# Layer 3 self-attention: scores computed a second time with keys in rows, in place of transposed exponentials

### What is the reference?

```python
q, k = gelu(rope(x @ wqr + bqr)), gelu(rope(x @ wkr + bkr))   # heads of width 8
v = gelu(x @ wkv + bkv) @ wv + bv
scores = einsum('bhqd,bhkd->bhqk', q, k) / sqrt(8)
scores = where(causal, -inf, scores)
out = softmax(scores, axis=-1) @ v                            # then @ wo + bo
```

### Which lines change?

The scores are computed twice. A "max" round has queries on the partitions as before and only feeds the maximum. A "turned" round has keys on the partitions, and its exponential is the operand of the weighted sum as it stands, so the transposes and the copies of their results go. There the maximum differs from column to column and can't be a bias: VectorE's negated maxima of a pair of heads (128 x 4 tiles x 2 heads) are split into three bf16 parts by four GpSimd operations, PE turns them into rows, ScalarE copies the rows, and PE adds them to the turned scores by a matmul with three rows of ones for each head. A round now holds both heads of a pair in two banks (1,024, 1,024 or 512 columns, three rounds for a pair, 24 in all), in a ring of three pairs of banks that both kinds of round share. In each step PE makes the turned round of five steps before, then the max round. Stacks of four pairs are made on PE instead of two. The mask is added by PE in both kinds. In PE's order the two halves of the batch are now finished first, then second, instead of the reverse. Some semaphores elsewhere are merged.

```diff
...
-        for hg in range(16 // HEADS4):
-            for i in range(NT) if hg == 0 else reversed(range(NT)):
-                n = 2 if i < 2 else 1
-                order = [HEADS4 * hg + h for h in (0, 2, 1, 3)]
-                L1A_UNITS += [(i, order[h:h + n]) for h in range(0, HEADS4, n)]
-                L1A_GROUPS.append((hg, i, range(len(L1A_UNITS) - HEADS4 // n, len(L1A_UNITS))))
-        L1A_GROUP_OF = [g for g, (_, _, units) in enumerate(L1A_GROUPS) for _ in units]
-        L1A_BATCHES = {NT * hg + NT - 1: (hg, range(NT)) for hg in range(16 // HEADS4 - 1)}
-        L1A_BATCHES[len(L1A_GROUPS) - NT // 2 - 1] = (16 // HEADS4 - 1, range(NT // 2, NT))
-        L1A_BATCHES[len(L1A_GROUPS) - 1] = (16 // HEADS4 - 1, range(NT // 2))
-        L1A_BATCH_AT = sorted(L1A_BATCHES)
...
+        PAIRS = 8
+        STRIPS = [[(3, 0)], [(2, 0), (0, 384)], [(1, 0)]]
+        ROUNDS = 3 * PAIRS
+        LAG, WEIGHTED_LAG = 5, 2
+        def l1a_len(n):
+            return P * (n + 1)
+        def round_len(r):
+            return sum(l1a_len(n) for n, _ in STRIPS[r % 3])
+        L1A_ORDER = []
+        for r in range(ROUNDS + LAG):
+            L1A_ORDER += [("turned", r - LAG)] if r >= LAG else []
+            L1A_ORDER += [("max", r)] if r < ROUNDS else []
+        def round_banks(kind, r):
+            at = 1024 * (L1A_ORDER.index((kind, r)) % 3)
+            return psum[:, at:at + 1024].rearrange("p (b k) -> p b k", b=2)
+        def round_free_pe(pe, kind, r):
+            at = L1A_ORDER.index((kind, r)) - 3
+            if at >= 0:
+                kind, r = L1A_ORDER[at]
+                pe.wait_ge(sig("l1a_negmax" if kind == "max" else "self_exp"), r + 1)
...
+        def weighted_step(m):
+            return 3 * (2 * (m // 3) + 1) + m % 3 + LAG + WEIGHTED_LAG
...
-        l1a_exp = [expd[0], expd[1], soft[0]]
-        l1a_turned = [probT[0], probT[1], soft[1]] + [joined[:, n, :] for n in (1, 2, 3)] + [wide_out[:, n, :] for n in (2, 3)]
...
+        def l1a_exp(n, x):
+            if n % 2:
+                v = (joined[:, 1:3, :].rearrange("p a t -> p (a t)"), wide_out[:, 2:4, :].rearrange("p a t -> p (a t)"), joined[:, 3, :])[x]
+            else:
+                v = big[:, 5632 + 1024 * x:5632 + 1024 * x + 2 * round_len(x)]
+            return v.rearrange("p (b t) -> p b t", b=2)
+        ones16 = sb("ones16", [P, P], BF16)
+        PARTS_AT = 64 + 3
+        max_parts = soft[0][:, 0:NT * P].bitcast(BF16)
+        max_rest = [sb(f"max_rest{i}", [P, NT, 2]) for i in range(2)]
+        negmax2 = [sb(f"negmax2_{i}", [P, NT, 2]) for i in range(2)]
+        def max_part(n, s):
+            return max_parts[:, NT * P * (n % 2):NT * P * (n % 2) + NT * P].rearrange("p (i b c) -> p i b c", i=NT, b=2)[:, :, :, s]
+        def max_lhsT(n, i):
+            at = NT * P * (n % 2) + P * i
+            return max_parts[:, at:at + PARTS_AT]
+        def max_rows(n):
+            return expd[0][:, 256 * (n % 2):256 * (n % 2) + 256].bitcast(BF16)
...
-        BY_SELECT = 2
+        BY_SELECT = 4
...
+            for step in range(weighted_step(3 * PAIRS // 2 - 1) + 3):
+                if step in STACK_STEPS:
+                    n = STACK_STEPS[step]
+                    pe.wait_ge(sig("l1a_stacked_" + stack_copier(n - 1 if n > 4 else 2)), (n + 1) // 2 if n > 4 else 2)
+                    l1a_stack_pe(pe, n)
+                for n in batches_at(step - 2):
+                    l1a_by_token_pe(pe, n)
+                if step % 3 == 1 and step >= 4 and (step - 4) // 3 < PAIRS:
+                    l1a_max_pe(pe, (step - 4) // 3)
+                if 0 <= step - LAG < ROUNDS:
+                    l1a_turned_pe(pe, step - LAG)
+                if step < ROUNDS:
+                    l1a_scores_pe(pe, step)
+                if 1 <= step <= 3:
+                    pe.wait_ge(sig("l1a_stacked_act"), 2)
+                    keep_clock_up(pe, 1, 7)
+                for m in range(3 * PAIRS // 2):
+                    if weighted_step(m) == step:
+                        l1a_weighted_pe(pe, m)
...
+        def l1a_scores_pe(pe, r):
+            n = r // 3
+            if n < BY_SELECT:
+                pe.wait_ge(sig("l1a_stacked_dve"), n + 1)
+                pe.wait_ge(sig("l1a_stacked_act"), n + 1)
+            else:
+                pe.wait_ge(sig("l1a_stacked_late"), STACKED_LATE)
+            round_free_pe(pe, "max", r)
+            banks, strips = round_banks("max", r), STRIPS[r % 3]
+            for i, at in strips:
+                for b in range(2):
+                    nc.tensor.matmul(banks[:, b, at:at + l1a_len(i)], stacks[1][half_rows(b), n, P * i:P * i + P],
+                                     stacks[0][half_rows(b), n, 0:l1a_len(i)], start=at == 0, stop=False, skip_group_check=True)
+            first, tiles = l1a_len(strips[0][0]) - P, len(strips)
+            for b in range(2):
+                mm = nc.tensor.matmul(banks[:, b, first:first + P * tiles].rearrange("p (t k) -> p t k", t=tiles), ident16[:, :],
+                                      hidden16[:, :].unsqueeze(1).broadcast_to([P, tiles, P]), start=False, stop=True, skip_group_check=True)
+            mm.then_inc(sig("self_scores"), 1)
+        def l1a_turned_pe(pe, r):
+            n = r // 3
+            round_free_pe(pe, "turned", r)
+            banks, strips = round_banks("turned", r), STRIPS[r % 3]
+            for i, at in strips:
+                k = NT - 1 - i
+                for b in range(2):
+                    nc.tensor.matmul(banks[:, b, at:at + l1a_len(i)], stacks[0][half_rows(b), n, P * k:P * k + P],
+                                     stacks[1][half_rows(b), n, P * k:T], start=at == 0, stop=False, skip_group_check=True)
+            for b in range(2):
+                own = banks[:, b, :].rearrange("p (t q) -> p t q", t=NT)[:, 0:3 * len(strips) - 2:3]
+                nc.tensor.matmul(own, hidden16[:, :], ident16[:, :].unsqueeze(1).broadcast_to([P, len(strips), P]),
+                                 start=False, stop=False, skip_group_check=True)
+            if r % 3 == 0:
+                pe.wait_ge(sig("l1a_max_kept"), n + 1)
+            for i, at in strips:
+                for b in range(2):
+                    mm = nc.tensor.matmul(banks[:, b, at:at + l1a_len(i)], ones16[half_rows(b, 3), :],
+                                          max_rows(n)[half_rows(b, 3), P * (NT - 1 - i):T], start=False, stop=True, skip_group_check=True)
+            mm.then_inc(sig("self_transposed"), 1)
+        def l1a_max_pe(pe, n):
+            pe.wait_ge(sig("l1a_max_parts"), 4 * n + 4)
+            if n == 0:
+                pe.wait_ge(sig("l1a_stacked_act"), 2)
+            else:
+                pe.wait_ge(sig("l1a_max_kept"), n)
+                done = [m for m in range(len(L1A_BATCHES)) if weighted_step(L1A_BATCHES[m][2] - 1) + 2 <= 3 * n + 4]
+                if done:
+                    pe.wait_ge(sig("self_divided"), len(done))
+            for i in range(NT):
+                mm = nc.tensor.matmul(bank[7][0:PARTS_AT, P * i:P * i + P], max_lhsT(n, i), ident16[:, :], start=True, stop=True)
+            mm.then_inc(sig("l1a_max_turned"), 1)
+        def l1a_weighted_pe(pe, m):
+            g, x = m // 3, m % 3
+            if m == 0:
+                pe.wait_ge(sig("self_v_kept"), 1)
+                pe.wait_ge(sig("l1a_stacked_act"), BY_SELECT)
+                pe.wait_ge(sig("l1a_stacked_dve"), BY_SELECT)
+            if x == 0 and g:
+                pe.wait_ge(sig("l1a_slots_kept"), g)
+            if x == 0 and g == PAIRS // 2 - 1:
+                pe.wait_ge(sig("self_divided"), g)
+                pe.wait_ge(sig("l1a_max_kept"), PAIRS)
+            pe.wait_ge(sig("self_exp"), 3 * (2 * g + 1) + x + 1)
+            for i, at in STRIPS[x]:
+                k = NT - 1 - i
+                for b, first, end in result_parts(g, k):
+                    for j in range(HEADS4):
+                        mm = nc.tensor.matmul(bank[b][SLOT * j:SLOT * j + SLOT, first:end], vals_self[:, k, l1a_head(HEADS4 * g + j), :],
+                                              l1a_exp(2 * g + j // 2, x)[:, j % 2, at + first - P * k:at + end - P * k],
+                                              start=k == 0, stop=k == NT - 1, skip_group_check=True)
+            mm.then_inc(sig("self_weighted"), 1)
...
-            for step in range(len(L1A_UNITS) + 6):
-                u = step
-                if u < len(L1A_UNITS):
-                    i, heads = L1A_UNITS[u]
-                    keys = P * (i + 1)
-                    act.wait_ge(sig("l1a_negmax"), u + 1)
-                    if u >= 3:
-                        act.wait_ge(sig("self_transposed"), u - 2)
-                    for n in range(len(heads)):
-                        ins = nc.scalar.activation(l1a_exp[u % 3][:, keys * n:keys * n + keys], bank[u % 3][:, keys * n:keys * n + keys],
-                                                   ACT.Exp, bias=negmax[u % 3][:, n:n + 1])
```

(143 more changed lines are left out.)

71 lines of the change are left out of this document (14 added, 57 removed).

### What did one profiled run look like?

How to read it: one execution, slowest core, us unless ns; L and a number is a source line. 1 busy time by engine, 2 the same in 40 slices (tenths; PEclk the granted TensorE clock), 3 DMA queues, 4 the chain that set the end, 5 groups by cost and what they waited for, 6 DMA issues and landing times.

```text
span 332.9 us, 5120 instructions; the slowest of 8 cores (325.4 to 332.9 us)
## 1 busy us (share of the span) xinstructions
PE 297.0 (89%) x1873; PEld 187.5 (56%) x1873; DVE 177.1 (53%) x387; ACT 165.6 (50%) x341; POOL 53.4 (16%) x79
## 2 busy tenths in 40 slices
PE   5978999999988889799999989988988898999887
PEld 2456987644446335365555558953454464556685
DVE  0635664286566677467877258616741216614452
ACT  1632643367442667356677436554663174533422
POOL 1600076803679500000000000000000000000000
PEclk9977999999999999679999999999999999999999
DMA  7996000000000028100000054000000000000000
GB/s 172 311 326 220 2 2 2 1 0 2 0 0 0 7 65 165 28 2 2 2 1 2 3 213 188 2 0 3 0 0 2 0 0 2 1 2 0 0 2 8
DMA packets 3440, 14.46 MB, mean 43 GB/s; under 512 B 792, under 2 KB 1496, under 8 KB 3032
## 3 DMA queue, kind: packets, MB, share of 16 engines
q1 hardware_dynamic: 3416, 14.14, 13.9%
HBM read 13.48 MB, written 0.66 MB: 42 GB/s over the span
## 4 chain that ended last, share of the span: by engine, by line
PE 53%; DVE 17%; ACT 10%; issue 8%; DMA 4%; SPq 3%; POOL 3%; DVEq 0%; ACTq 0%; POOLq 0%
PE psum L850 5%; PE psum L1412 4%; PE psum L786 3%; PE psum L218 3%; PE psum L1029 3%; POOL big L1151 3%; PE psum L1471 3%; PE psum L230 3%; PE psum L1399 2%; PE psum L799 2%; SPq L1272 2%; ACT squares L243 2%; PE psum L2172 2%; DMA big<-laid_out 2%; DMA w_sb<-in_weights 2%
## 5 line engine op out<-in xcount | busy, mean ns | idle before, releaser
L218 PE MATMUL psum<-ident 128*128 128x512 bf16 x188 | 49.7, 379 | 0.0
L1529 DVE TENSOR_REDUCE negmax<-psum 128x1 f32<-128x384 f32 (+3 forms) x48 | 28.5, 598 | 17.0 <-PE psum L1402 16.3
L1029 PE MATMUL psum<-x_pad,w_sb 128*128 128x512 f32 x64 | 29.3, 598 | 0.5 <-DVE big L1101 0.5
L1496 ACT ACTIVATE expd<-psum,negmax 128x384 f32<-128x384 f32 (+3 forms) x41 | 20.9, 541 | 16.1 <-DVE negmax L1529 16.1
L218 PEld LDWEIGHTS psum<-ident 128*128 128x128 bf16 x188 | 18.1, 99 | 15.9 <-issue 1.8
L896 DVE TENSOR_REDUCE smax<-psum 128x4 f32<-128x308 f32 x28 | 13.2, 473 | 14.3 <-PE psum L786 14.3
L1399 PE MATMUL psum<-big 64*128 64x128 bf16 (+3 forms) x64 | 17.9, 320 | 3.2 <-DMA big<-laid_out 2.4
L850 PE MATMUL psum<-vals,probT 128*128 128x27 f32 (+7 forms) x148 | 20.4, 276 | 0.0
L1412 PE MATMUL psum<-w_sb,expd 128*128 128x128 f32 x106 | 18.6, 293 | 1.8 <-ACT probT L929 0.5
L850 PEld LDWEIGHTS psum<-vals,probT 128*128 128x128 f32 (+1 forms) x148 | 18.4, 191 | 1.9 <-issue 1.8
L786 PE MATMUL psum<-kheads,qT 128*128 128x308 f32 (+1 forms) x72 | 19.2, 385 | 0.3
(11 more groups left out here) (383 smaller groups left out, 610.5 us busy)
## 6 DMA issues: line engine op xcount, KB each, us to landing
w_sb<-in_weights SPq DMA_DIRECT2D x1, 3264.0 KB, 11.5
w_sb<-in_weights SPq DMA_DIRECT2D x1, 2048.0 KB, 17.9
w_sb<-in_weights SPq DMA_DIRECT2D x1, 1104.0 KB, 20.5
w_sb<-in_weights SPq DMA_DIRECT2D x1, 896.0 KB, 9.6
w_sb<-in_weights SPq DMA_DIRECT2D x1, 832.0 KB, 22.7
big<-laid_out SPq DMA_DIRECT2D x8, 96.0 KB
w_sb<-in_weights SPq DMA_DIRECT2D x1, 720.0 KB, 23.9
w_sb<-in_weights SPq DMA_DIRECT2D x1, 704.0 KB, 11.3
```

Of the source, the lines that this page charges most:

```text
L218: nc.tensor.matmul(bank[b].rearrange("p (n c) -> p n c", n=4), ident16[:, :], ident16[:, :].unsqueeze(1).broadcast_to([P, 4, P]), start=Tr ...
L1029: nc.tensor.matmul(bank[n], w("l0f_w1", 512 * e + P * blk, 512 * e + P * blk + P), x_all, start=True, stop=True)\
L1496: ins = nc.scalar.activation(l1a_exp[u % 3][:, keys * n:keys * n + keys], bank[u % 3][:, keys * n:keys * n + keys], ACT.Exp, bias=negmax[u ...
L1529: nc.vector.tensor_reduce(negmax[u % 3][:, 0:nh], bank[u % 3][:, 0:nh * keys].rearrange("p (h k) -> p h k", h=nh), X, ALU.max, negate=True ...
```

### How fast was the old version?

| | |
|---|---|
| time, median of 3 runs | 333.99 us (333.04 to 348.31) |
| profiled execution, its time | 334.7 us |
| its span on the slowest core | 332.9 us (cores: 325.4 to 332.9) |
| PE busy | 297.0 us, 89% |
| VectorE busy | 177.1 us, 53% |
| ScalarE busy | 165.6 us, 50% |
| GpSimd busy | 53.4 us, 16% |
| mean granted TensorE clock on that core | 0.974 |

### Did it help?

Change in run time: -3.2%.

The kernel after took 322.64 us (median of 4 runs, 321.96 to 324.18) against 333.9 us: a ratio of 0.968, 95% interval 0.963 to 0.973, or 11.3 us less. The forecast was 319 us, in a range of 309 to 332. In some executions of most kernels here some cores show a lower granted clock and the time is some per cent longer; medians count these executions, ratios leave them out.

What follows compares the result with a forecast made beforehand. PE was taken to bound layer 3's loop. From 334 us, 9 for wait and clock and 9 for the shorter loop came off, giving 316; with 3 held back for hand-offs the forecast was 319 us, range 309 to 332.

Steps and rivals of the forecast that it cites:

- the block gets shorter: Layer 3's round loop, from about 121.5 to 187.5 us, was to take 48 us in place of 66.
- the 3 us held back: Allowance on the total for hand-offs that no profile row prices: 3 us added to the sum of 316.
- the wait for the late rows and the low clock after it: Early in layer 3's loop, PE's wait for DMA-returned key and query rows (5 to 6 us) and low clock (some 4) vanish.
- PE bounds the loop: In layer 3's round loop PE is busy nearly all of each 14.4 us head group; VectorE and ScalarE stay below it.
- a step would take 1.5 to 1.6 us: New loop in layer 3: 24 steps at 1.5 to 1.6 us, 38 us, plus about 10 us to fill and drain.
- the 17.6 us booked for them: PE time freed in layer 3's loop by removing 160 transposes, at 0.44 us for four.
- the 81,920 columns: Columns of scores, masks and maxima on PE: 47 us one after another, about 29 us if row halves overlap.
- The weighted sums: Weighted-sum matmuls on PE in layer 3's loop were to stay near 10 us.
- the overlap of the two row halves: PE matmuls on rows 0 to 63 and 64 to 127 run together, cutting the added columns from 47 to 29 us.
- its adverse case: Row halves do not overlap, PE stalls, clock drops: loop some 75 us, total 343; slower by over 2% had chance 0.08.
- the chain reduction, four GpSimd operations, turning and copy: Path from the max round to the turned round; in the adverse case it stalls PE by 1.5 us a pair.
- four pairs stacked on PE: Four pairs stacked on chip give the late DMA until round 12, so 5 to 6 us of waiting should vanish.

### Why was the prediction right, and where its steps missed?

The main cause of the 11.3 us is that PE, which limits the block in both kernels, needs 12.4 us for a group of four heads instead of 14.5, and it needs less because the scores for the maximum now run as pairs on rows 0 to 63 and 64 to 127: 1.72 us for a group instead of 3.41. The rest of the exchange is even: the second computation of scores with its masks, maxima and their turning takes PE 5.65 us, the transposes that it replaces took 5.58. The number that shows it: with the max rounds alone put in the order of one head after the other, a group took 14.42 us at a clock of 0.99, against 14.47 in the kernel before and 12.41 in the kernel after. PE's waits play a smaller part, 0.8 us a group before and 0.4 after. The other cause is the clock: giving the kernel before the stacking of four head pairs on PE instead of two held the clock at 1.00 and brought some 3 us (331.25 us, ratio 0.991), and left a group at 14.47 us. The other 8 us came only with the new rounds.

**That the block gets shorter: right; by how much: half of the forecast.** The prediction put it at 48 us in place of 66, 18 less, hence 15 us off the total after 3 us held back. Measured, the block fell from 65.3 to 56.0 us in the mean of the cores, 9.3 less. The total came closer, 11.3 us, for reasons that the sum did not have: the 3 us held back, and about 2 us gained outside this block or in the spread of the cores. That part of the agreement is luck.

**That 9 us would come from the wait for the late rows and the low clock after it: mis-sized, by 6 us.** The row of 5.61 us in the chain of waits was the flight time of the transfer. PE itself stood idle for 2.4 us on that core and 2.0 on the one without a dip, since it was still at work on the first group while the data flew. Nor did the 2 us go free: the kernel before with four pairs on PE and all clocks at 1.00 needs 62.3 us for the block, as good as the 62.4 of the core that had waited with its clock up. What was left is the clock: dummy matmuls alone, which held it at 1.00, brought the kernel before to 331.4 us (ratio 0.993). So 2 to 3 us were there where 9 were booked.

**That PE bounds the loop, before and after: right.** PE waited 0.8 us in a group of 14.47 before. VectorE and ScalarE were busy for 6.9 us each in a group of 12.41 after, some 28 us in four groups, near the 28 and 30 forecast.

**That a step would take 1.5 to 1.6 us, 38 us for 24 of them, and filling and draining 10: both mis-sized, and the errors run against each other.** Measured, six steps take 12.4 us, so a step takes 2.07 and 24 of them 49.6; filling and draining are left with some 6 us. The transposes were worth more than the 17.6 us booked for them (5.58 us a group, 22 in four). The added columns cost more than their price too: the 81,920 columns, which take in the turning of the maxima, were put at 29 us and took 9.3 us a group, 37 in four. The price was a slope between two lengths of matmul, and a slope leaves out what each matmul costs whatever its length: pairs of 512 and of 256 columns took 0.32 and 0.22 us, so by an estimate from these two some 0.1 us of each pair does not depend on its columns. The weighted sums were right (10.3 against 10).

**That the overlap of the two row halves is what makes the added matmuls affordable: right, and the main point; the price of losing it was far too low.** The prediction had 29 us for scores, masks and maxima with overlap and 47 without, and its adverse case ended at 343 us. With the same matmuls ordered one head after the other in both kinds of round the kernel took 385.4 us. At full clock one turned round takes 1.59 us that way against 0.86, and then the clock falls to 0.50 for 100 us. With the max rounds alone split it took 335.0 us at best, about the time of the kernel before, with the turned rounds alone 365.3. So the sign of this change hangs on the order of two loops.

**That the chain reduction, four GpSimd operations, turning and copy could stall PE by 1.5 us a pair: it does not.** PE's wait for GpSimd's last part is 0.44 us in a pair where it occurs in mid-loop (1.4 us in the first); five steps stand between the two kinds of round.

**That four pairs stacked on PE give the late rows time enough: right, and more necessary than the sum said.** The kernel after with two pairs only took 335.3 us, as long as the kernel before: PE waited 5.6 to 7.2 us for the transfer and ran at a clock of 0.50 for long. The two halves of the change are not additive: without the stacking the new rounds bring nothing, without the new rounds the stacking brings some 3 us.

What stays open: whether the old rounds, with their transposes, would have gained as much from two heads of a pair side by side on the two row halves; no run tried it, and it is the simplest rival to this change. Open too is why 1.7 us of the four groups' 8.2 do not arrive in the block (62.3 to 55.8 is 6.5). The fuller pipeline takes longer to fill and to drain, and the trace shows PE idle for 1.4 us ahead of the first turned maxima, but no run took it apart; nor did one trace what was gained outside the block.

### What carries over to other kernels?

A chain of waits over one period of a loop shows a path, not how full an engine is. Read beside it what the busiest engine waited for, and sum its time from the start of each instruction to the start of the next by kind: here the chain gave PE 58% while PE waited for 0.8 us of 14.5. When a change swaps several things at once, put one of them back and take the loop's period where the clock is up. Order matmuls on 64 rows so that the two row halves alternate; here the new layout gained nothing per group without it. And have the data of the next units there in time, since a faster loop comes to a fixed transfer sooner. In a chain, a transfer's row is its flight; what it costs is the idle time of the engine that waits for it.

### What did the runs show of the hardware that was not expected?

- PE's clock fell to 0.50 (1.2 of 2.4 GHz) and stayed there for 100 us while the trace showed PE 20.00 us busy in each 20, when matmuls on 64 rows and on 3 rows ran one half at a time; the same matmuls with the halves alternating kept it at 1.00. Before the fall PE had been busy for 11.78 of 12 us at 0.98. The Trainium skill, "TensorE: Matmul & The Clock Gate", section "What's actually happening", says that a monitor passes more or fewer of the clock's pulses by how busy PE has been of late. The two levels agree with the trace; that the low one held while the profile's busy column was full does not, if that column is taken for how busy PE was, and there the measurement decides. Why it fell stays open.
- A dip outlives the wait beside it: with a wait of 7.2 us, the clock of one core was still at 0.50 through two windows of 10 us in which PE was busy throughout, and seven others were back at 1.00 by 155 us after waits of 5.6 to 7.2 us. The kernel before, with its transposes, was back at 1.00 by 149 us.
- A pair of 512-column matmuls on different row halves took 0.32 us, as long as a lone one followed by a matmul on all rows (0.31 to 0.32).
- The pairing held over a whole loop: 16 score matmuls of 128 to 512 columns took 1.72 us, from start to start, as eight pairs on different row halves in the kernel after, and 3.41 us in the kernel before and in the one with the max rounds apart.
